# A four-block attention and MLP kernel: norms per batch inside the stages, two attentions as one row of work, and the learned key in the output projection

**Profile.** One profiled execution on the slowest core, in us unless ns is written; L12 is line 12 of the kernel. 1 busy time (PEld: TensorE's weight loads), 2 busy tenths in 40 slices (PEclk: granted clock), 3 DMA queues, 4 the chain that ended last, 5 costly groups with the idle time before them and its releaser, 6 DMA issues.

```text
span 1709.5 us, 28517 instructions
## 1 busy us (share of the span) xinstructions
PE 1554.8 (91%) x9824; PEld 1185.0 (69%) x9824; DVE 951.3 (56%) x3417; ACT 918.0 (54%) x2821; POOL 48.9 (3%) x45
## 2 busy tenths in 40 slices
PE   6999798999999997999999997979968987978885
PEld 4666586787878785787878876856646656855553
DVE  3666514454545455454545545158967992177775
ACT  4899623444444442444444442238856882288995
POOL 2000000000000000000000000010010000000000
PEclk9999998999999997999999997989988997999998
DMA  6000102010100101010010000010000000000000
GB/s 266 2 2 2 58 1 105 1 44 14 44 14 9 49 1 57 1 43 14 1 57 1 1 1 1 1 50 2 1 13 7 32 2 13 1 1 8 8 2 25
DMA packets 10845, 40.63 MB, mean 24 GB/s; under 512 B 2384, under 2 KB 2640, under 8 KB 8656
## 3 DMA queue, kind: packets, MB, share of 16 engines
q1 hardware_dynamic: 10704, 38.82, 6.2%
HBM read 37.77 MB, written 1.05 MB: 23 GB/s over the span
## 4 chain that ended last, share of the span: by engine, by line
PE 72%; issue 9%; DVE 9%; ACT 8%; POOL 1%; DMA 1%; SPq 0%; DVEq 0%; POOLq 0%; ACTq 0%
PE bank L609 7%; PE bank L612 7%; PE bank L664 7%; PE bank L624 6%; PE bank L651 6%; PE bank L632 6%; PE bank L582 5%; PE bank L492 5%; PE bank L591 5%; ACT probs L782 5%; PE bank L478 3%; PE bank L640 3%; PE bank L516 3%; ACT pT L791 2%; DVE probs L1025 2%
## 5 line engine op out<-in xcount | busy, mean ns | idle before, releaser
L782 ACT ACTIVATE probs<-probs,negmax 128x256 f32<-128x256 f32 (+1 forms) x640 | 351.2, 559 | 44.3 <-DVE negmax L1025 44.3
L846 ACT ACTIVATE pT<-bank 128x512 f32<-128x512 f32 x128 | 76.5, 597 | 387.7 <-PE bank L640 387.7
L492 PE MATMUL bank<-ident,probs 128*128 128x128 f32 x1536 | 237.9, 284 | 40.0 <-ACT pT L791 27.4
L492 PEld LDWEIGHTS bank<-ident,probs 128*128 128x128 f32 x1536 | 168.5, 142 | 140.8 <-issue 83.5
L1144 DVE TENSOR_REDUCE stats<-bank 128x1 f32<-128x257 f32 x256 | 108.4, 425 | 227.5 <-PE bank L632 226.5
L791 ACT ACTIVATE pT<-bank 128x512 f32<-128x512 f32 x352 | 211.2, 601 | 38.9 <-PE bank L492 38.3
L1025 DVE CUSTOM_DVE_ANT_0 probs<-bank,mask_a 128x256 f32<-128x256 f32 (+1 forms) x384 | 173.6, 508 | 68.9 <-PE bank L478 55.8
L478 PE MATMUL bank<-kT,q_res 32*128 32x256 f32 (+1 forms) x1280 | 144.2, 450 | 3.5 <-DVE q_res L976 2.2
L651 PE MATMUL bank<-pT,probs 128*128 128x256 f32 x512 | 131.8, 380 | 2.7 <-ACT pT L846 2.7
L782 ACT ACTIVATION_READ_ACCUMULATOR probs<-probs,negmax 128x1 f32 x640 | 133.6, 209 | 0.0
L632 PE MATMUL bank<-kT,pT 128*128 128x257 f32 x512 | 132.0, 380 | 0.3 <-ACT pT L829 0.3
(11 more groups left out here) (114 smaller groups left out, 2460.1 us busy)
## 6 DMA issues: line engine op xcount, KB each, us to landing
w_m<-in_w SPq DMA_DIRECT2D x6, 1024.0 KB, 7.8
g_qkv<-in_g SPq DMA_DIRECT2D x4, 1536.0 KB, 6.6
q_res<-in_g SPq DMA_DIRECT2D x4, 1536.0 KB, 6.4
w_qkv<-in_w SPq DMA_DIRECT2D x3, 768.0 KB, 4.6
g_bv<-in_gbv SPq DMA_DIRECT2D x8, 256.0 KB, 6.8
g_o<-in_go SPq DMA_DIRECT2D x4, 512.0 KB, 3.4
q_res<-in_go SPq DMA_DIRECT2D x4, 512.0 KB, 3.5
rows<-in_rows SPq DMA_DIRECT2D x1, 1664.0 KB, 14.6
```

The costliest lines, as they stand in the source:

```text
L492: last = nc.tensor.transpose(out[:, n * P:(n + 1) * P], probs[:, u % PROBS, q * T + t * P:q * T + (t + 1) * P], ident[:, :])
L782: last = nc.scalar.activation(s, s, ACT.Exp, bias=negmax[:, u % PROBS, k:k + 1], scale=-1.0, accum_out=sums[:, tile % 2, q, j * c.res + r: ...
```

**Timings so far.**

- time, median of 3: 1711.76 us
- profiled execution: time, span: 1711.39 us, 1709.5 us
- granted clock, mean: 0.958
- PE busy: 1554.8 us (91%)
- VectorE busy: 951.3 us (56%)
- ScalarE busy: 918.0 us (54%)
- GpSimd busy: 48.9 us (3%)

**Task.**

```python
# block 0: 16 heads of 16; keys and values from [context, x]; then an RMS norm and an MLP
kv = concat([ctx, x], axis=1)
y  = softmax(q(x) @ k(kv).T / 4 + mask) @ v(kv) @ out_w + x
x  = x + gelu_tanh(rmsnorm(y) @ w1) @ w2
# block 1: 16 heads of 128, twice, each with one learned key and value per head
for j in (1, 2):
    h = layernorm(x)
    kh = concat([heads(ctx @ wk), bias_k]); vh = concat([heads(ctx @ wv), bias_v])
    x = x + softmax(heads(h @ wq) @ kh.T / sqrt(128)) @ vh @ wo
x = x + gelu(layernorm(x) @ w_fc1) @ w_fc2
# block 2: 16 heads of 16: self attention, then cross attention, then an MLP
h = layernorm(x); x = x + attention(h, h, h, mask_self) @ w_ao
h = layernorm(x); x = x + attention(h, ctx, ctx, mask_cross) @ w_co
x = x + gelu_tanh(layernorm(x) @ w1) @ w2
# block 3: 32 query heads of 8 over 8 key heads; a last layer norm
x = layernorm(x + gqa(x, ctx, ctx, mask) @ Wo)
```

**Patch.** Every norm is now done one batch at a time. Statistics and scaling of a batch are issued between the units of the stage that makes its rows, its transposes go through bank 7 (V_BANK in the wide stages), and only the last batch's norm falls into the next stage. The two attentions of block 2 are one row of eight parts, so that the cross attention's first batch follows the self attention's last without a drain. The drain of the first and of the third small stage is issued between the first steps of the MLP behind it. The learned key's product is accumulated with the last heads' output projection. The adding of the output biases moves from VectorE to GpSimd where VectorE did it. The first load of x and of the context is split, with batch 0 ahead. The scaled rows share memory with `y_rows` and no longer with `pT`.

```diff
...
-    Small("0", kv=4, kinds="add", scale=1.0 / 16, vrow="v0", orow="o0", w=0),
-    Small("2", scale=0.25, vrow="v2", orow="o2s", w=1, self_kv=True, group=2, turn_lag=5, copy_lag=3),
-    Small("2c", scale=0.25, vrow="v2c", orow="o2c", w=0, group=2, turn_lag=5, copy_lag=3),
-    Small("3", res=4, kinds="add", scale=8.0 ** -0.5, vrow="v3", orow="o3", w=1, vector_copies=(0,)),
+    Small("0", [Part("0", b, "v0", "o0", 0, False, None, "l0") for b in range(B)], kv=4, kinds="add", scale=1.0 / 16),
+    Small("2", [Part("2", b, "v2", "o2s", 1, True, "l21", "l22") for b in range(B)]
+          + [Part("2c", b, "v2c", "o2c", 0, False, "l22", "l23") for b in range(B)],
+          scale=0.25, group=2, turn_lag=5, copy_lag=3, host="l21"),
+    Small("3", [Part("3", b, "v3", "o3", 1, False, "l3t", "l3") for b in range(B)], res=4, kinds="add",
+          scale=8.0 ** -0.5, vector_copies=(0,), host="l3t"),
 ]
...
+            load(hT[:, 0, :, :], a["xT"][0], "s_first")
...
+            load(hT[:, 1:B, :, :], a["xT"][1:B].rearrange("b p k t -> p b k t"), "s_rest")
+            load(ctxT[:, 1:B, :, :], a["ctxT"][1:B].rearrange("b p k t -> p b k t"), "s_rest")
...
-            def norm(name, src=z):
-
-                st = S[name]
-                for b in range(B):
-                    if src is z:
-
-                        pe.wait_ge(sem("l_z"), st.at("l_z", 0, b + 1))
-                    for q in range(QT):
-                        for k in range(KT):
-                            last = nc.tensor.transpose(bank[b][:, k * T + q * P:k * T + (q + 1) * P],
-                                                       src[:, b * QT + q, k * P:(k + 1) * P], ident[:, :])
-                    last.then_inc(sem("l_t"), 1)
-
-                pe.wait_ge(sem("l_h"), end(name, "l_h", 1))
-                pe.wait_ge(sem("l_hv"), end(name, "l_hv", 1))
+            def turn_rows(name, b, out):
+
+                if NORMS[name][0] == "raw":
+                    pe.wait_ge(sem("m_out"), S["m2"].at("m_out", b, 1))
+                else:
+                    pe.wait_ge(sem("l_z"), S[name].at("l_z", 0, b + 1))
+                src = x_rows if NORMS[name][0] == "raw" else z
+                for q in range(QT):
+                    for k in range(KT):
+                        last = nc.tensor.transpose(out[:, k * T + q * P:k * T + (q + 1) * P],
+                                                   src[:, b * QT + q, k * P:(k + 1) * P], ident[:, :])
+                last.then_inc(sem("l_t"), 1)
...
+                    for p in c.normed(s):
+                        free(c.use("n", p))
+                        name, b = (c.host, B - 1) if p < 0 else (c.parts[p].norm, c.parts[p].b)
+                        turn_rows(name, b, bank[7])
...
+                        if b == 0 and after:
+                            for s in {1: [2, 3], 2: [4, 5, 6], 4: [7, 8, 9, 10, 11],
+                                      8: range(12, c.last_slot() - c.count + 1)}.get(f, []):
+                                after(c.count + s)
+                        elif b == 0 and f == 8:
+                            turn_rows(before, B - 1, bank[7])
+                        elif b >= 1 and f == NORM_AT:
+                            if b == 1:
+                                rows_turned(pe, before, B - 1)
+                            else:
+                                rows_turned(pe, own, b - 2)
+                            turn_rows(own, b - 1, bank[7])
...
+                    with_key = h == H1 - 1 and g == G1 - 1
                     for q in range(QT):
                         last = mm(bank[Y_BANK[q]][:, 0:D], oT1[:, n % H1, q * P:(q + 1) * P], g_o[g % 2][:, h, :],
-                                  start=(h == 0), stop=(h == H1 - 1))
-                    last.then_inc(sem("b_y"), 1)
+                                  start=(h == 0), stop=(h == H1 - 1 and not with_key))
+                    if with_key:
+
+                        pe.wait_ge(sem("d_tout"), st.at("d_tout", 0, b + 1))
+                        pe.wait_ge(sem("c_keyout"), st.at("c_keyout", 0, G1))
+                        for q in range(QT):
+                            last = mm(bank[Y_BANK[q]][:, 0:D], p_keyT[:, b, q * P:(q + 1) * P], key_out[:, :],
+                                      start=False, stop=True)
...
+                    if n == 0:
+                        pe.wait_ge(sem("b_v"), st.at("b_v", 0, 2))
+                        turn_rows(before, B - 1, bank[V_BANK])
...
+                    if h == H1 - 1 and u > UNITS - B:
+                        if u + 1 < UNITS:
+                            pe.wait_ge(sem("b_v"), st.at("b_v", 0, 2 * u + 4))
+                        else:
+                            pe.wait_ge(sem("d_tout"), st.at("d_tout", 0, B - 1))
+                        turn_rows(own, u - (UNITS - B) - 1, bank[V_BANK])
...
-            def learned_key(j):
-                st = S[f"d1{j}"]
-                pe.wait_ge(sem("c_keyout"), end(f"b1{j}", "c_keyout", 1))
-                pe.wait_ge(sem("b_yout"), end(f"b1{j}", "b_yout", 1))
-                for q in range(B * QT):
-                    last = nc.tensor.transpose(bank[4 + q // B][0:G1 * H1, q % B * P:(q % B + 1) * P],
-                                               p_key[:, q, :], ident[:, :])
-                    if q % B == B - 1:
-                        last.then_inc(sem("d_t"), 1)
-                for b in range(B):
-
-                    if b == 0:
-                        pe.wait_ge(sem("d_tout"), st.at("d_tout", 0, 1))
-                    elif b == 2:
-                        pe.wait_ge(sem("d_tvout"), st.at("d_tvout", 0, 1))
-                    for q in range(QT):
-                        last = mm(bank[b][:, q * D:(q + 1) * D], p_keyT[:, (b * QT + q) * P:(b * QT + q + 1) * P],
-                                  key_out[:, :], start=True, stop=True)
-                    last.then_inc(sem("d_y"), 1)
-
             pe.wait_ge(sem("s_first"), 80)
-            attention(SMALL[0])
-            norm("l0")
-            mlp(0)
-            for j in (1, 2):
-                norm(f"l1{j}")
-                wide(j)
-                learned_key(j)
-            norm("l1m")
-            mlp(1)
-            norm("l21")
+            c = SMALL[0]
+            slot = attention(c)
+            for s in range(c.count + 2):
+                slot(s)
+            mlp(0, "l0", "l11", slot, c)
+            wide(1, "l11", "l12")
+            wide(2, "l12", "l1m")
...
+            def take_rows(name, b, src):
+
+                kind, eps, scale, offset, by = NORMS[name]
+                act.wait_ge(sem("l_t"), S[name].at("l_t", 0, b + 1))
+                for k in range(KT):
+                    last = nc.scalar.activation(hT[:, b, k, :], src[:, k * T:(k + 1) * T], ACT.Identity,
+                                                bias=col(offset, k) if offset else 0.0,
+                                                scale=col(scale, k) if scale else 1.0)
+                last.then_inc(sem("l_hs"), 1)
...
             def row_stats(name, b, src):
+                    last = v.bn_aggr(mv[:, b * QT + q, :], bn[:, q, :])
...
+                    v.tensor_scalar(ms[:, at], mv[:, at, 1], eps, None, ALU.add).then_inc(sem("l_eps"), 1)
+
+            def norm_rows(name, b, src):
...
+                dve.wait_ge(sem("l_rstd"), st.at("l_rstd", 0, b + 1))
+                if kind == "last":
                     dve.wait_ge(sem("l_z"), st.at("l_z", 0, b + 1))
-                    for q in range(b * QT, (b + 1) * QT):
+                for q in range(b * QT, (b + 1) * QT):
+                    if kind == "rms":
+                        last = v.tensor_scalar(z[:, q, :], src[:, q, :], rstd[:, q:q + 1], None, ALU.mult)
+                    elif kind == "ln":
+                        last = v.tensor_scalar(z[:, q, :], src[:, q, :], mv[:, q, 0:1], rstd[:, q:q + 1],
+                                               ALU.subtract, ALU.mult)
...
+                        if c.y_slot(p) + 5 == slot:
+                            norm_rows(x.norm, x.b, dst)
...
-                    xs = x_rows[:, bass.ds(b * QT, QT), :]
-                    v.tensor_tensor(xs, xs, row2(f"m{n}"), ALU.add).then_inc(sem("m_resid"), 1)
-                    dve.wait_ge(sem("m_resid"), st.at("m_resid", b, 1))
+                    if b >= 1:
+                        norm_rows(own, b - 1, x_rows)
+                    added(dve, f"m{n}", b)
                     dve.wait_ge(sem("m_y"), st.at("m_y", b, 1))
                     for q in range(QT):
                         xq = x_rows[:, b * QT + q, :]
-                        last = v.tensor_tensor(xq, bank[6 + q][:, 0:D], xq, ALU.add)
+                        last = v.tensor_tensor(xq, bank[4 + q][:, 0:D], xq, ALU.add)
...
-                for q in range(B * QT):
-                    last = v.tensor_tensor(x_rows[:, q, :], x_rows[:, q, :], row(f"o{j}"), ALU.add)
-                last.then_inc(sem("e_bias"), 1)
-                dve.wait_ge(sem("e_bias"), 2 * j)
...
```

(206 more changed lines are left out.)

589 lines of the change are left out of this document (286 added, 303 removed).

**Predicted.** TensorE was taken to bound the kernel nearly everywhere, waiting at the joints. Savings of 88 us there, 4 at the end and 3 from split loads, less 12 of norm work, left about 83: 1629 us, range 1610 to 1656.

**Outcome.** New time over old: 0.9647, so faster.

The changed kernel takes 1650.39 us, median of four runs (1646.89 to 1652.94), against 1711.73 us before (median of four; 1705.52 to 1713.47); the ratio is 0.9647 with a 95% interval of 0.9614 to 0.9679. The profiled execution took 1648.13 us, its span is 1645.7 us, and its mean granted clock is 0.978 where it was 0.958.

What follows compares the result with a forecast made beforehand.

Steps and rivals of the forecast that it cites:

- attention to MLP 7 and its drain 4: Joint from the attention to the first MLP: about 7 us saved, plus some 4 us of drain filled by MLP steps.
- MLP to wide attention 8: Joint from the first MLP to the first wide attention: 8 us saved.
- split loads 3: Start of the kernel: splitting the first loads saves 3 us.
- For each wide stage it had 14: Ends of the two wide attention stages: 14 us saved at each, learned key included.
- The end was put at 4: End of the kernel, where a power is followed by four batches of scaling: 4 us saved.
- the sum had 8: Joint from the second MLP to the third block: 8 us saved.
- 33 us of joints and drains: Block 2: between attentions 12 plus 7 drain and refill, into the MLP 7 plus 4, last MLP 3 us saved.
- about 1.5 us for each of some 8 batches: Norm work inside attention stages with VectorE nearly full: a cost of 12 us in all.
- the strongest way to the other side: Attentions: VectorE and the shared bank hold TensorE back 12.5 us in each of nine stages, ending at 1730 us; slower 0.02.

**Why the prediction was right in its direction and range, and 21 us too far.**

**The main cause of the gain.** Before the change all four batches waited at each joint (the place between two stages) for one norm, and TensorE stood still or ran at half clock. With each batch's norm done while TensorE has other batches to work on, its idle time fell by 42.1 us and its busy time, for the same 9824 matmuls, by 21.7 us. With the scaling, transposes and copies of one joint alone put back between the two wide attentions, the kernel took 1658.45 us in place of 1650.39, and the granted clock in the 16 us around that joint was 0.61 in place of 1.00. In the traces that joint costs 9.8 us, where the change gained 12.8 us for each wide stage. Only this one joint was put back; for the others, the drains, the split loads and the learned key, the gain is read from the stretches and not tested. The forecast named this mechanism, faster with a chance of 0.96, 1629 us in a range of 1610 to 1656; measured were 1650.39 us against 1711.73.

**The terms that held.** Up to the first wide attention the sum had 22 us (attention to MLP 7 and its drain 4, MLP to wide attention 8, split loads 3), and 22.3 were measured. For each wide stage it had 14, and 12.8 and 12.7 came. The end was put at 4, and block 3 with it gave 4.2. The second MLP, up to the third block (called block 2 here), gave 11.2 where the sum had 8: TensorE's idle time in it fell by 6.7 us, and its busy time by 4.5 us, from 62.0 to 57.5, as the granted clock rose from 0.91 to 1.00.

**The step that failed.** For block 2 the sum had 33 us of joints and drains, less most of the 12 us that norm work inside the attention stages was to cost, at "about 1.5 us for each of some 8 batches". What came out of block 2 was 0.6 us. The mis-sized term is the second one. A part of the joined row (one batch of one of the two attentions; there are eight) took 37.9 us where it had taken 30.4, and over the five parts between the six copies of the values this makes 5 x 7.5 = 37.5 us. The joints and drains gave about what the sum had: with the six norms' transposes and copies left out, and with them TensorE's wait for bank 7, block 2 took 320.0 us where it took 356.9 before the change, 36.9 us less.

The reason is that wait, and not the norm's transposes and copies. The norm's transposes go through bank 7, one of the eight buffers for TensorE's results, right behind the next part's values. VectorE, which works in order, copies the values out only after the maxima, the outputs and the scaling that stand before them. TensorE waits some 4.5 us for it in each of six parts, 27.3 us in all, and then runs at a lowered clock: in the 9.3 us behind a wait the granted clock was 0.50 to 0.79. With the transposes and copies of these six norms left out but the wait kept, the kernel took 1652.82 us, no less than with them. With the wait left out too, it took 1612.38 us and a part took 30.8 us. Both are single runs, but the four runs of the changed kernel spread over only 6.1 us. So the wait for one bank costs about 40 us, of which 28.7 are the wait itself.

**What of that could have been seen.** The forecast named "VectorE and the one shared bank" as the strongest way to the other side, with a kernel that ends at 1730 us, but its own sum charged only for VectorE's time. Before the change bank 7 was used four times in a part of sixteen slots, each use four slots behind the one before. The change put a fifth use, the norm's, into the gap between values and queries, one slot behind the values' second half and two ahead of the queries. The order of the bank's uses stood in the changed code; with it, the price was VectorE's lag behind TensorE. That lag is what the wait measures: with the transposes moved to the end of the next slot the first copy came no earlier, each wait shrank by only 1.0 us, and the kernel took 1643.99 us (1637.78 to 1655.57), not clearly different from the change as made. The 1625 us expected of that run were missed for the same reason: the lag was not priced.

A second bank for the norm was not tried, as all eight are in use in this stage. The Trainium skill (PSUM — Partial Sum Buffer, "PSUM bank collisions raise a hardware error") says that two engines may not touch the same bank in the same 32 partitions at once, other columns included, and so advises semaphores by bank and not by address; no run here shows it.

Open is how the 11.7 us beyond the wait divide between half clock and the refilling of the pipeline. Open is also whether the wait goes when the values' copy stands earlier in VectorE's order, or when the norm's transposes stand elsewhere in the part; no run tried either.

**What to carry to other kernels.**

Moving a serial step into the neighbouring stages pays what the joint costs in idling and in the half clock behind it, here 9.8 us for the joint between the wide stages. But before fitting a new use of a buffer into a full pipeline, list the buffer's uses in slot order and ask how far the engine that empties it runs behind: a use that is cheap in work (1.1 us of transposes) cost TensorE a 4.5 us wait and, behind the first of them, 9.3 us at half clock. Test it by keeping the wait and leaving out the work, and then leaving out both.

**What the runs showed of the hardware.**

Two things were not expected. First, the same scaling on VectorE (128x256, float32) took very different times before the change, by what GpSimd did beside it. With GpSimd idle, in the joint between the wide stages, and with GpSimd adding and preparing masks, in the joint inside block 2 (start us, us, engine, line, count):

```profile
668.59 2.67 DVE L933 TENSOR_SCALAR pT<-x_rows,mv,rstd 128x256 f32<-128x256 f32 x8 [1.75 <-POOL rstd L1274]
```

```profile
1277.07 6.42 DVE L933 TENSOR_SCALAR pT<-x_rows,mv,rstd 128x256 f32<-128x256 f32 x8 [1.76 <-POOL rstd L1274]
...
1277.88 1.36 POOL L1268 TENSOR_TENSOR x_rows<-x_rows,rows 128x512 f32<-128x512 f32 x1 [0.85 <-DVE pT L933]
```

Eight scalings took 2.67 us in the one and 6.42 us in the other; of the 48 scalings at this line, the median one took 0.407 us and the longest 1.424 us. When the joint between the wide stages was put back into the changed kernel, with GpSimd's adds of 128x512 running beside the scalings, they were slow there too:

```profile
637.69 5.53 DVE L1050 TENSOR_SCALAR y_rows<-x_rows,mv,rstd 128x256 f32<-128x256 f32 x8
```

In the changed kernel only two scalings stand together, GpSimd adds a batch after that batch's scaling, and the 48 of this form take 0.401 to 0.413 us each. The Trainium skill (GPSIMD Engine Reference, "1. Specifications") says that GpSimd shares its interfaces to SBUF with VectorE, with contention for some VectorE instructions; the trace agrees, with 6.42 us beside 2.67.

Second, GpSimd's power depends on its width in this range: 128x8 took 1.64 us (median of eight), 128x2 took 0.70 us (median of 32). Split by batch it costs more in sum, 2.8 us for four, but the last batch waits only 0.70 us for it.
